# A graph network's edge passes: VectorE's step after the linear map in two halves of two tiles

### What does this kernel compute?

```python
# layer 1
out_s = (einsum('eu,uo->eo', xs_e * es[:, None], W_ss) / sqrt(64)
         + einsum('eud,ed,uo->eo', xv_e, ev, W_vv) * ISQ3 / sqrt(32)) * ISQ2
out_v = (einsum('eu,ed,uv->evd', xs_e, ev, W_sv) * ISQ3 / sqrt(64)
         + einsum('eud,e,uv->evd', xv_e, es, W_vs) * ISQ3 / sqrt(32)) * ISQ2
messages = concatenate([out_s, out_v.reshape(-1, 96)], axis=1) * sigmoid(edge_scalars @ W_rad.T + b_rad)
agg = segment_sum(messages, dst, num_segments=n)
# layer 2
w = silu(edge_scalars @ Wfc1 / sqrt(16)) @ Wfc2 / sqrt(64)
mid0 = w0 * e0 * sh0;  mid1 = w3 * einsum('eum,em->eu', e1, sh1) / sqrt(3)
mid2 = w1[:, :, None] * e0[:, :, None] * sh1[:, None, :];  mid3 = w2[:, :, None] * e1 * sh0[:, :, None]
# the means of mid0..mid3 over each destination, then Wa, Wl2_s and Wl2_v
```

### What was edited?

In layer 1, `scale` runs its four instructions twice, first on tiles 2 and 3 after the second map of the step, then on tiles 0 and 1 after the fourth. In layer 2 (`edges_conv` with `cross` false), ScalarE's `take_scalars` and VectorE's two instructions in `combine` are split in the same way, and the first half of `take_scalars` stands inside the copy loop, behind k = 2. TensorE waits for the first half ahead of the loop and for the second ahead of k = 2. Layer 0 has the same code with one part of four tiles.

```diff
+        parts = [slice(0, SUB)] if cross else [slice(2, SUB), slice(0, 2)]
+        n_parts = len(parts)
...
-                reach(pe, sig["combined"], t)
+                reach(pe, sig["combined"], n_parts * t - n_parts + 1)
                 reach(pe, sig["sel_made"], t)
                 for k in range(SUB):
+                    if k == 2 and n_parts == 2:
+                        reach(pe, sig["combined"], n_parts * t)
...
+                    if k == 2 and n_parts == 2 and present(t, T):
+                        take_scalars(t, p, 0)
...
+            def take_scalars(t, p, i):
+                reach(act, sig["linear"], SUB * t + SUB // n_parts * (i + 1))
+                if i == 0:
+                    reach(act, sig["summed"], SUB * t - SUB)
                 for col, n, to in s_columns:
-                    ins = act.activation(mapped[p][:, :, to:to + n], m_ps[:, :, col:col + n], ACT.Copy)
+                    ins = act.activation(mapped[p][:, parts[i], to:to + n], m_ps[:, parts[i], col:col + n], ACT.Copy)
                 ins.then_inc(sig["scalars_taken"], 1)
...
+                for i, js in enumerate(parts):
+                    tiles = SUB // n_parts
+                    reach(dve, sig["scalars_taken"], n_parts * t + i + 1)
+                    dve.tensor_tensor(e_s[:, js, :, :], m_ps[:, js, e_col:e_col + NV].unsqueeze(2).to_broadcast([P, tiles, 3, NV]),
+                                      e4[:, js, 1:4].unsqueeze(3).to_broadcast([P, tiles, 3, NV]), ALU.mult).then_inc(sig["e_s"], 1)
+                    reach(dve, sig["e_s"], n_parts * t + i + 1)
+                    dve.tensor_tensor(mapped[p][:, js, v_col:width].rearrange("p j (i c) -> p j i c", i=3),
+                                      m_ps[:, js, x_col:e_col].rearrange("p j (i c) -> p j i c", i=3), e_s[:, js, :, :],
+                                      ALU.add).then_inc(sig["combined"], 1)
...
-                reach(pe, sig["scaled"], t)
+                reach(pe, sig["scaled"], 2 * t - 1)
                 reach(pe, sig["sel_made"], t)
                 for k in range(SUB):
+                    if k == 2:
+                        reach(pe, sig["scaled"], 2 * t)
...
-                reach(dve, sig["linear"], SUB * t + SUB)
...
+                for i, js in enumerate((slice(2, SUB), slice(0, 2))):
+                    reach(dve, sig["linear"], SUB * t + 2 * i + 2)
+                    dve.tensor_tensor(e_s[:, js, :, :], m_ps[:, js, D:192].unsqueeze(2).to_broadcast([P, 2, 3, NV]),
+                                      e4[:, js, 1:4].unsqueeze(3).to_broadcast([P, 2, 3, NV]), ALU.mult).then_inc(sig["e_s"], 1)
+                    dve.tensor_tensor(msg[p][:, js, 0:NS], m_ps[:, js, 0:NS], rad[p][:, js, 0:NS], ALU.mult)
+                    reach(dve, sig["e_s"], 4 * t + 2 * i + 1)
+                    dve.tensor_tensor(e_s[:, js, :, :], m_ps[:, js, NS:D].rearrange("p j (i c) -> p j i c", i=3), e_s[:, js, :, :],
+                                      ALU.add).then_inc(sig["e_s"], 1)
+                    reach(dve, sig["e_s"], 4 * t + 2 * i + 2)
+                    dve.tensor_tensor(msg[p][:, js, NS:D].rearrange("p j (i c) -> p j i c", i=3), e_s[:, js, :, :],
+                                      rad[p][:, js, NS:D].rearrange("p j (i c) -> p j i c", i=3), ALU.mult).then_inc(sig["scaled"], 1)
```

More of the change, by code:

```diff
@@ L736, in take_both @@
                         ec.take_out(act, t - 1, 1 - p, k)
-            def take_scalars(t, p):
-                reach(act, sig["linear"], SUB * t + SUB)
-                reach(act, sig["summed"], SUB * t - SUB)
+                    if k == 2 and n_parts == 2 and present(t, T):
[4 more added lines that the diff above has]
+                    reach(act, sig["summed"], SUB * t - SUB)
                 for col, n, to in s_columns:
-                    ins = act.activation(mapped[p][:, :, to:to + n], m_ps[:, :, col:col + n], ACT.Copy)
+                    ins = act.activation(mapped[p][:, parts[i], to:to + n], m_ps[:, parts[i], col:col + n], ACT.Copy)
                 ins.then_inc(sig["scalars_taken"], 1)
@@ L747, in _ @@
             rolled(act, T, [(lambda t, p: silu(t, p % 2), 0)] + [(copies, 1)] * cross
-                   + [(lambda t, p: take_both(t, p % 2), 2, 1), (lambda t, p: take_scalars(t, p % 2), 2)]
+                   + [(lambda t, p: take_both(t, p % 2), 2, 1), (lambda t, p: take_scalars(t, p % 2, n_parts - 1), 2)]
                    + [(lambda t, p: ec.store_sel(act, t, p % 2), 3)] * keep_sel, 4)
@@ L772, in combine @@
                 ec.make_sel(dve, t, p, keep_sel)
-                reach(dve, sig["scalars_taken"], t + 1)
                 e4 = pr.edge4[:, bass.ds(t * (SUB * 6), SUB * 6)].rearrange("p (j k) -> p j k", j=SUB)
[L776 to L781, removed]
+                for i, js in enumerate(parts):
[7 more added lines that the diff above has]
+                                      ALU.add).then_inc(sig["combined"], 1)
             rolled(dve, T, [(messages, 1), (lambda t, p: combine(t, p % 2), 2)], 4)
@@ L896, in sigmoid @@
                 reach(act, sig["radial"], t + 1)
-                reach(act, sig["scaled"], t - 1)
+                reach(act, sig["scaled"], 2 * t - 2)
                 act.activation(rad[p][:, :, :], rad_ps[:, :, 0:D], ACT.Sigmoid).then_inc(sig["sigmoid_done"], 1)
```

### What did one profiled run look like?

The page is one execution under the profiler, slowest core; times in us unless marked ns, Lnnn a source line. Parts: engine busy times, 40 slices in busy tenths (PEclk is TensorE's granted clock), DMA queues, the critical chain, the costliest instruction groups (busy, mean ns, idle before and its releaser), DMA issues. The chain is left out here.

```text
span 6391.5 us, 143840 instructions
## 1 busy us (share of the span) xinstructions
PE 4789.8 (75%) x33666; PEld 4305.5 (67%) x33666; DVE 4864.4 (76%) x16917; ACT 3843.5 (60%) x10104; POOL 4055.8 (63%) x4009
## 2 busy tenths in 40 slices
PE   3444999944446887899899956665788888886777
PEld 3333888844445776899788845565677777775777
DVE  2112888859996776677677759997899999995887
ACT  0001555548885554799755539997566777664555
POOL 5776555547765665677566646664766666662776
PEclk6555999965658999899999988988899999997776
DMA  7765666658885665688665548997333333332776
GB/s 148 123 117 120 195 195 193 197 152 235 235 234 145 167 168 139 179 228 230 183 167 168 166 112 254 266 262 208 91 100 100 100 100 100 99 101 73 196 196 180
DMA packets 858859, 1057.60 MB, mean 165 GB/s; under 512 B 245652, under 2 KB 559862, under 8 KB 858656
## 3 DMA queue, kind: packets, MB, share of 16 engines
q1 hardware_dynamic: 647008, 700.82, 38.2%
q0 software_dynamic: 183552, 298.16, 20.3%
q10 hardware_dynamic: 28224, 57.82, 2.7%
HBM read 632.09 MB, written 424.17 MB: 165 GB/s over the span
## 5 line engine op out<-in xcount | busy, mean ns | idle before, releaser
L490 POOL DMA_INDIRECT n_s_rows<-sums,n_s_idx x1568 | 1599.8, 1020 | 648.4 <-issue 444.3
L393 POOL DMA_INDIRECT l_e_g<-table_a,l_e_gidx x1176 | 1177.8, 1002 | 805.1 <-DMA l_e_gidx<-in_edge_index 298.6
L425 ACT ACTIVATE l_e_out<-l_e_sums 128x192 f32<-128x192 f32 (+3 forms) x1568 | 484.7, 309 | 247.1 <-PE l_e_sums L688 133.5
L680 PE MATMUL l_m_ps<-l_w,l_turned 128*128 128x96 f32 (+2 forms) x3920 | 543.5, 270 | 0.1
L393 POOL DMA_INDIRECT l_e_g<-table_c,l_e_gidx x392 | 457.0, 1166 | 131.2 <-issue 131.2
L728 ACT ACTIVATE l_turned<-l_turn_ps 128x384 f32<-128x384 f32 (+1 forms) x784 | 335.0, 437 | 338.8 <-PE l_turn_ps L673 330.1
L680 PEld LDWEIGHTS l_m_ps<-l_w,l_turned 128*128 128x128 f32 x3920 | 525.9, 192 | 16.4 <-ACT l_turned L728 15.8
L1927 ACT ACTIVATE l_turned<-l_turn_ps 128x384 f32<-128x384 f32 x784 | 368.1, 482 | 275.6 <-PE l_turn_ps L1821 272.7
L393 POOL DMA_INDIRECT l_e_g<-table_x,l_e_gidx x392 | 392.4, 1001 | 171.8 <-issue 116.5
L211 POOL DMA_INDIRECT first<-first_rows,first_idx x392 | 381.1, 972 | 148.6 <-issue 137.0
L1110 PE MATMUL n_acc_a<-n_w,n_xa 128*128 128x160 f32 x784 | 227.8, 467 | 330.0 <-DMA n_xb<-in_xT_narrow 325.5
(11 more groups left out here) (282 smaller groups left out, 16199.1 us busy)
## 6 DMA issues: line engine op xcount, KB each, us to landing
l_e_drow<-in_dst_rows SPq DMA_DIRECT2D x294, 257.0 KB
table_x<-n_x SPq DMA_DIRECT2D x196, 320.0 KB, 4.1
n_x<-table_x SPq DMA_DIRECT2D x196, 320.0 KB
table_a<-n_f SPq DMA_DIRECT2D x196, 320.0 KB
sums<-l_e_out SPq DMA_DIRECT2D x98, 384.0 KB
sums<-l_e_out SPq DMA_DIRECT2D x98, 328.0 KB
sums<-l_e_out SPq DMA_DIRECT2D x98, 324.0 KB
table_a<-p_h ACTq DMA_DIRECT2D x98, 320.0 KB
```

The source lines that it names most:

```text
L393: pool.indirect_dma_start(out=self.rows_in[k][p][:, j, 0:D], out_offset=None, in_=table, in_offset=bass.IndirectOffsetOnAxis(ap=self.gathe ...
L425: act.activation(self.out[p][:, j, 0:self.width], self.o_ps[k % 2][:, 0:self.width], ACT.Copy).then_inc(self.sig["out_ready"], 1)
L490: pool.indirect_dma_start(out=self.rows[p][:, j, :], out_offset=None, in_=self.sums, in_offset=bass.IndirectOffsetOnAxis(ap=self.idx[p][:, ...
L680: mm = pe.matmul(m_ps[:, j, cuts[q]:cuts[q + 1]], turned[k % 2][:, q * P:(q + 1) * P], w[:, c_m + cuts[q]:c_m + cuts[q + 1]], start=True, ...
```

### How fast was the old version?

| | |
|---|---|
| runs, median (lowest to highest) | 6394.97 us (6389.43 to 6422.47), 3 runs |
| profiled execution: its time, its span | 6393.3 us, 6391.5 us |
| busy in the span: PE, DVE, ACT, POOL | 75%, 76%, 60%, 63% |
| in 500 us of edge layer 1 (2000 to 2500 us): PE, DVE, ACT, POOL busy | 415.94, 387.13, 266.59, 349.62 us |
| in 500 us of edge layer 2 (3200 to 3700 us): PE, DVE, ACT, POOL busy | 486.49, 393.95, 290.49, 334.74 us |
| granted TensorE clock in both stretches | 1.00 |

### What was predicted before the run?

TensorE and VectorE waiting in turn were taken to bound both edge passes, with GpSimd next in layer 1. Gains of 44 us (layer 1) and 13 us (layer 2) gave 6395 - 57 = 6338 us; predicted 6340, range 6300 to 6378.

### Did it help?

The kernel needs nearly the same time, 0.37% less.

The changed kernel took 6373.27 us (median of 10 runs, 6365.36 to 6381.32), the kernel before 6393.09 us beside it (10 runs, 6389.07 to 6422.47): ratio 0.9963, 95% interval 0.9952 to 0.9975, so some 24 us or 0.37% less by the ratio (the two medians lie 20 us apart). The forecast was 6340 us in a range of 6300 to 6378: the time lies inside the range, but the gain is less than half of the 57 us that the sum gave, and a time within 0.5% of the one before had been given a chance of 0.16, against 0.78 for a greater gain.

What follows compares the result with a forecast made beforehand.

Steps and rivals of the forecast that it cites:

- That TensorE and VectorE wait for each other in layer 1: Layer 1: TensorE waits 0.97 us a step for VectorE's last instruction, VectorE 1.09 us for the fourth map.
- The fixed cost of the shorter instructions: Layer 1: four more VectorE instructions, about 130 ns fixed each, cost 0.4 us a step, mostly in idle time.
- The copy of the first turned tile as the next gate: Layer 1: the first map needs ScalarE's copy, so about 0.75 us of 0.97 comes back, a step of 5.0 us.
- That GpSimd binds next, with 5.22 us for its four gathers and their issue gaps: Layer 1: GpSimd's gathers then bind the step at an expected 5.3 us, a gain of 44 us.
- Layer 2: Layer 2's pass: TensorE's loads wait 0.39 us a step for VectorE, at most 38 us; 13 us counted as gain.
- The way to slower: Both passes: extra fixed costs land on the chain, 0.4 us a step, 6473 us at worst; chance of slower 0.06.

### Why the forecast gain came out at less than half

**The main cause.** The change took 24 us off instead of 57 because layer 1 kept its step: it was forecast to fall from 5.75 to 5.3 us (44 us) and fell from 5.73 to 5.68 us (4 us in the trace, 11 us with layer 1's halves alone, interval 3 to 19). The time that TensorE got back was lost again waiting for gathered rows. With nothing but the gathers' index load moved one step ahead of SyncE's other transfers, the changed kernel's step in layer 1 fell to 5.34 us and its time by about another 40 us, to 0.9901 of the kernel before (0.9878 to 0.9925). The same move of the index load without the halves measured 0.9991 (0.9981 to 1.0001). So two loops of nearly the same length stood side by side, VectorE's hand-over to TensorE and the supply of rows, and the change shortened one.

**That TensorE and VectorE wait for each other in layer 1: right.** Before, TensorE stood 0.97 us a step for VectorE's last instruction while VectorE idled 1.09 us for the last map. With halves these waits fell from 84.1 to 28.8 us and from 95.3 to 7.7 us in 500. That nothing else was close behind is what did not hold.

**The fixed cost of the shorter instructions: right.** It was put at 0.4 us of VectorE a step, mostly in idle time. VectorE's busy time from 1960 to 2540 us rose from 435.98 to 467.99 us, 32.0/98 = 0.33 us a step. The Trainium skill's page "VectorE: DVE Perf Modes", in the section "The TRN2 errata — SBUF-src ops pay a fixed extra latency per instruction", says that VectorE pays a fixed cost per instruction and that small tiles therefore pay it again and again; this trace agrees: the product of two SBUF tiles took 359 ns for 192 elements after, against 561 ns for 384 before.

```profile
L962 DVE TENSOR_TENSOR l_msg<-l_e_s,l_rad 128x192 f32<-128x192 f32 x176 | 63.2, 359 | 6.0
```

```profile
L951 DVE TENSOR_TENSOR l_msg<-l_e_s,l_rad 128x384 f32<-128x384 f32 x87 | 48.8, 561 | 3.0
```

**The copy of the first turned tile as the next gate: right as far as the runs show.** With the halves kept and the index load moved ahead, TensorE's weight load for the map waited 31.1 us in 500 for ScalarE's copies of the turned tiles, where it had not waited before.

```profile
PEld l_m_ps L871 <- ACT l_pT L913: 31.1, 70, 0.6
```

TensorE's wait for VectorE was still 24.1 us. That this copy alone would leave a step of 5.0 us no run shows, since GpSimd bound the step at a greater length.

**That GpSimd binds next, with 5.22 us for its four gathers and their issue gaps: the step that failed.** GpSimd's instructions and the issue gaps were added up as if its gathers could always start. The 46.0 us in 500 for which GpSimd waited for the index, in the same row of the profile, were left out of the sum, and with them the loop behind that wait. After VectorE's first product of a step, SyncE waits for the selection matrix, loads the next selection row, stores the results of an earlier step and only then issues the index load of the step three further on; then come the landing, the four gathers and the next product. In the changed kernel the part from the product to the index load's issue took 3.95 us and the part from there to the product 13.0 us, which makes 17.0/3 = 5.65 us a step, against the 5.68 us measured. That was just enough for the 5.73 us before. A shorter step found the rows late, and VectorE's idle time ahead of its first product went to 67.7 us in 500. The size of GpSimd's own term was right for a kernel in which the index comes in time: 5.3 us forecast, 5.34 us measured with the earlier index load, GpSimd then without a break.

The Trainium skill's page "DMA: Bandwidth & Descriptors", in the section "Anatomy of one DMA — SWDGE (gpsimd) path", says that a semaphore's wait takes place on the issuing sequencer ahead of dispatch. This trace agrees: SyncE stood 236.6 us in 500 at the selection row's load, for VectorE, with the store and the index load behind it (220.0 us before).

```profile
SPq L371 <- DVE l_e_sel L415: 236.6, 88, 6.3
```

**Layer 2: right.** The forecast took 13 us out of a wait of at most 38 us, since ScalarE's copy of the first turned tile would gate the map. The step fell from 5.85 to 5.70 us, 14 us, and with layer 2's halves alone the kernel took 0.9976 of the time before, about 15 us. The wait for VectorE (33.2 us in 500) went, and one for ScalarE's copy (26.2 us) came.

**The way to slower** (fixed costs on the chain in both passes) did not come about: VectorE's busy time rose by 32.0 us in layer 1 and by 31.4 us in layer 2 (3180 to 3780 us), and yet both passes got shorter, so most of it fell into VectorE's idle time.

**TensorE's clock** fell with the late rows. The granted clock was 0.97 in layer 1 with the halves and 1.00 before (of the levels 1.2 and 2.4 GHz, so mostly the higher one). With the halves, TensorE stood up to 2.4 us at a time for late products; after two such stands, of 1.30 and 1.22 us between 2405 and 2410 us, the clock was 0.71 in the next 5 us. With the halves kept and the rows in time it was 1.00 again. What part of the lost time it had by itself isn't measured apart from the rows: 3% of a step of 5.68 us, 0.17 us, is an estimate of the most, for a TensorE that sets the whole step, against the 0.34 us by which the step fell.

### What carries over to other kernels?

Before the compute loop of a step is shortened, add up the loop that feeds it as well, from the issue of the first small load to the use of the data, and compare it with the steps that it runs ahead times the new step; an engine's busy time plus issue gaps is only the floor. The wait for an index alone does not tell whether that loop binds: GpSimd's was 46.0 us in 500 with the rows just in time and 48.4 us with the index load a step earlier. The time from the last gather to the use of its rows tells it, 3.6 us in the one and 9.3 us in the other. In a queue that works in order, put loads that run ahead in front of those that wait for the step in hand.

### What did the runs show of the hardware?

An index load of 6 KB, issued just behind a store of 320 KB on the same queue, let the gathers start only 4.5 us later (2198.11 to 2202.63), and after the last gather instruction 3.5 us passed until VectorE had the rows (2207.60 to 2211.12): 8.0 us together, more than the 5.0 us of the gathers' instructions between them.
